# Head attention on eight cores: the context products of two steps issued together

### What is the reference?

```python
h = maximum(layernorm(x), 0)                                   # 1024 x 128
q, k, v = (h @ W split into 8 heads of 16, for W in (Wq, Wk, Wv))
scores = where(adj > 0, q @ k.T / 4, -1e9)                     # 1024 x 1024 a head
ctx = softmax(scores) @ v
x = x + ctx @ Wo + bo
```

### What does the change do?

In `block.tensor`, the context products of step g-1 were issued in step g, behind its second fill. Now every even step from 2 on issues those of steps g-2 and g-1 there, eight behind one another, and an odd step issues none. Behind the last step those of steps 30 and 31 follow. VectorE's and ScalarE's programs are as they were.

```diff
@@ -1180,11 +1180,13 @@
                 scores(g, (2, 3))
                 for use in uses[1:2]:
                     fill(use)
-                if g:
-                    context(g - 1)
+                if g and g % 2 == 0:
+                    for before in (g - 2, g - 1):
+                        context(before)
                 for use in uses[2:]:
                     fill(use)
-            context(HEAD_STEPS - 1)
+            for g in (HEAD_STEPS - 2, HEAD_STEPS - 1):
+                context(g)
```

### What did one profiled run look like?

The page is one execution under the profiler, slowest core; times in us unless marked ns, Lnnn a source line. Parts: engine busy times, 40 slices in busy tenths (PEclk is TensorE's granted clock), DMA queues, the critical chain, the costliest instruction groups (busy, mean ns, idle before and its releaser), DMA issues.

```text
span 314.9 us, 4353 instructions; the slowest of 8 cores (312.6 to 314.9 us)
## 1 busy us (share of the span) xinstructions
PE 295.0 (94%) x1529; PEld 139.2 (44%) x1529; DVE 204.2 (65%) x469; ACT 146.2 (46%) x270; POOL 69.0 (22%) x65
## 2 busy tenths in 40 slices
PE   8898899998998999999999999999998799988994
PEld 3443344445323333434343443432354379653784
DVE  2985627258375889776767689720046988759882
ACT  1406326144344746565656555568523446325450
POOL 1105999993034700000000003000003000120000
PEclk9999999999799999999999999999999999999998
DMA  6999500000014500101010100000000000000000
GB/s 157 328 311 349 201 0 0 0 3 0 0 46 107 126 6 21 28 0 24 4 29 0 28 0 3 0 1 2 1 3 0 0 2 0 0 2 1 0 35 33
DMA packets 6934, 14.59 MB, mean 46 GB/s; under 512 B 1920, under 2 KB 3584, under 8 KB 6912
## 3 DMA queue, kind: packets, MB, share of 16 engines
q1 hardware_dynamic: 6144, 12.73, 13.2%
q0 software_dynamic: 768, 1.57, 2.2%
HBM read 10.58 MB, written 0.52 MB: 35 GB/s over the span
## 4 chain that ended last, share of the span: by engine, by line
PE 76%; DVE 10%; DMA 5%; ACT 4%; issue 2%; SPq 2%; POOL 0%; DVEq 0%
PE banks L1123 9%; PE banks L1302 9%; PE banks L1109 9%; PE banks L1110 8%; PE banks L1047 8%; DMA k_rows<-in_adj 5%; PE banks L953 4%; DVE junk L642 3%; PE banks L1033 2%; PE banks L1058 2%; PE banks L1201 2%; PE banks L963 2%; PE banks L907 2%; PE banks L1270 2%; PE banks L1266 2%
## 5 line engine op out<-in xcount | busy, mean ns | idle before, releaser
L561 DVE CUSTOM_DVE_ANT_0 junk<-banks,noedge 128x1024 bf16<-128x1024 f32 x64 | 77.5, 1223 | 23.5 <-PE banks L1047 18.1
L833 ACT ACTIVATE work<-banks 128x512 f32<-128x512 f32 x128 | 69.2, 595 | 45.1 <-PE banks L1110 45.0
L1109 PE MATMUL banks<-noedge_t,identb_s 128*128 128x512 bf16 x128 | 48.7, 381 | 0.0
L1110 PE MATMUL banks<-q_rows,k_rows 99*128 99x512 bf16 x128 | 48.6, 380 | 0.0
L335 POOL TENSOR_TENSOR rstd<-var,minus_half 128x4 f32<-128x4 f32 x8 | 8.2, 1030 | 164.9 <-DVE var L455 164.9
L1302 PEld LDWEIGHTS banks<-wh,work 128*128 128x128 f32 x256 | 31.7, 191 | 5.9 <-ACT work L888 2.1
L1123 PE MATMUL banks<-work,vp 128*32 128x512 f32 x256 | 34.0, 604 | 0.0
L1302 PE MATMUL banks<-wh,work 128*128 128x129 f32 x256 | 33.2, 278 | 0.4
L1047 PE MATMUL banks<-k_rows,q_rows 96*128 96x512 bf16 x112 | 33.1, 379 | 0.4 <-DVE rowmax L561 0.3
L888 ACT ACTIVATE work<-work 128x512 f32<-128x512 f32 x32 | 19.9, 629 | 19.7 <-DVE work L670 16.5
L670 DVE SCALAR_TENSOR_TENSOR work<-qp,fcol,banks 128x512 f32<-128x512 f32 x32 | 23.1, 743 | 5.2 <-PE banks L1270 4.9
(11 more groups left out here) (163 smaller groups left out, 390.6 us busy)
## 6 DMA issues: line engine op xcount, KB each, us to landing
stage<-in_adj SPq DMA_DIRECT2D x4, 512.0 KB, 10.1
k_rows<-in_adj SPq DMA_DIRECT2D x4, 512.0 KB, 13.8
stage<-in_adj_t SPq DMA_DIRECT2D x4, 512.0 KB, 12.1
k_rows<-in_adj_t SPq DMA_DIRECT2D x4, 512.0 KB, 12.6
q_rows<-qp SPq DMA_DIRECT2D x48, 32.0 KB, 2.0
k_rows<-kp POOLq DMA_DIRECT2D x24, 64.0 KB, 2.9
late_s<-in_late_pack SPq DMA_DIRECT2D x1, 600.0 KB, 15.7
gru_s<-in_gru_pack SPq DMA_DIRECT2D x1, 579.0 KB, 7.2
```

The costliest lines, as they stand in the source:

```text
L561: v.tensor_tensor_reduce(junk[:, n % 2, :], two_banks(bank), noedge[:, t, :], 1.0, LOWEST, ALU.add, ALU.max, rowmax[:, b, at:at + 1]).then ...
L833: a.activation(work[:, n % PROBS, :], psum[:, 4 + n % 3, :], ACT.Exp, scale=HD ** -0.5).then_inc(S["prob_ready"], 1)
L1109: mm(psum[:, 4 + n % 3, :], identb_s[:], noedge_t[:, kt, c], start=True, stop=False)
L1110: mm(psum[:, 4 + n % 3, :], k_rows[0:ROWS + PARTS, head, kt * P:(kt + 1) * P], q_rows[0:ROWS + PARTS, head, c], start=False, stop=True).th ...
```

### How fast was the old version?

| | before |
|---|---|
| time, median of 2 runs | 317.18 us (316.95 to 317.41) |
| the profiled execution's own time | 316.71 us |
| its span | 314.9 us |
| TensorE busy in 170:190 us | 20.00 us of 20.00 |
| VectorE, ScalarE busy in 170:190 us | 15.31, 11.22 us |
| granted TensorE clock from 85 to 250 us | 1.00 |
| L561, row maximum | x64, 1223 ns mean |
| L833, exponential | x128, 595 ns mean |
| L1123, context products | x256, first 109.9 us, last 227.8 us |

### What did the forecast say?

TensorE was taken to bound the head stage; -2.4 + 2.3 + 1.4 + 0.8 + 0.3 = +2.4 us gave 319.6 us, put at 319.2 us as slot stalls may be partly absorbed, range 316.0 to 321.6.

### Did it help?

Run time went up by 0.63%.

| | before | after |
|---|---|---|
| time, median | 316.99 us (16 runs) | 318.99 us (17 runs) |
| ratio after to before | | 1.0063, 95% interval 1.0046 to 1.008 |
| span of the profiled execution | 314.9 us | 317.4 us |
| head stage on core 1 | 124.32 us | 126.13 us |
| TensorE busy in it | 123.66 us | 122.55 us |

A forecast was written before the change was run, and what follows sets the result against it.

The forecast's parts named there:

- The saving: Head stage, fifteen pairs of contexts: each takes 2.00 us against 2.16 for two apart, so 2.4 us gained.
- Steps with max: Steps 5, 9, 13, 17, 21: the third use waits for the first's slot, 0.45 us each, 2.3 us lost.
- Steps with three fills: Steps 1 and 3: three maxima outlast the products once the context leaves, about 0.7 us stall each, 1.4 us lost.
- Steps without fills: Last seven steps: scores wait on slower exponentials with three banks, about 0.25 us in three pairs, 0.8 us lost.
- Other uses: Step 19: a turn there waits some 0.3 us.
- the other side: Whole kernel: lag between engines hides the stalls, only the saving at the changes stays, 314.8 us; no separate chance given.

### Why was the prediction right?

The forecast was +0.6% by the slow side, 319.2 us in a range of 316.0 to 321.6; the kernel took 318.99 us against 316.99, ratio 1.0063. The sign and the size of the whole were right, and so, in the main, was the mechanism of the loss. But several terms of the sum were mis-sized and one was nearly absent, and their errors cancelled: that the forecast is so near is partly luck.

**The main cause.** Taking the contexts out of the odd steps lost more than putting them together gained: 5.4 us against 3.6 in the head stage, and 5.2 of the 5.4 around the odd steps whose row fills or max transposition came to wait for VectorE. A context had stood between two row fills that use the same slot, and covered the time in which VectorE takes the maximum of the first. Without it the second of these fills waits for VectorE: it can start 1.93 us after the first, and TensorE has only 1.57 us of work between them, of which about 0.25 us is the max transposition, which cost 0.01 us directly ahead of a context. In the measured step (17) that lost 0.61 us beyond the context's own time. Over the stage the row fills waited seven times, 3.1 us, where they had waited once, 0.3 us. When the max uses were moved to even steps, beside the pairs, the kernel fell from 318.99 to 314.7 us and its head stage from 126.13 to 121.94, while the same move in the kernel before took the stage only from 124.32 to 123.34. That move takes away the wait for the slot and the transposition's own visit together, so how much each is worth by itself is counted from the trace and not shown by a run.

**The saving.** The prediction put 0.16 us on each of 15 pairs, 2.4 us, from the two contexts at the stage's end, which took 1.91 us to the next product. Pairs within the stage take 1.85, 1.94 with the gap before them, against 1.09 for a lone context; so a pair saves 0.24, 3.6 us in all. This term was too small by a third. The two contexts at the end were a poor model of a pair: the next product there belongs to another stage, and the second context needs exponentials that end only at about the time when it can start. Which of these costs the 0.06 us was not tested. With the two contexts of a pair in the same even steps but not behind one another, the kernel took 321.94 us and the stage 129.12, so being together is worth 3.0 us in all, and 0.24 us in eleven of the fifteen pairs. The Trainium skill, TensorEngine Tiling (Array Packing), Key Properties, says that a change of the tiling mode drains TensorE; this case is in line with it: going into 32-column products and out of them once more costs 0.24 us.

**Steps with max.** The wait of the third fill for its slot was foreseen at 0.45 us in each of five steps (5, 9, 13, 17, 21), 2.3 us. The stretches around them lost 2.57 us in four and 1.09 in the fifth, step 21, 3.7 us in all. The wait itself was foreseen well, 0.36 us in step 17. Two things were missing. The first is that the transposition, which the forecast let pass at its old price, takes 0.24 us more once the context is gone: the forecast counted the wait only from the transposition's end. The second is step 21, where VectorE was already behind with the statistics of the projected rows: before, the context filled part of TensorE's wait, and when it left, a recorded wait of 0.30 us became one of 1.16 us, so nothing of the context's time came back there. Step 21, before and then after:

```profile
191.99 0.60 PE L1047 MATMUL banks<-k_rows,q_rows 96*128 96x512 bf16 x2 [0.30 <-DVE rowmax L561]
```
```profile
189.67 0.60 PE L1047 MATMUL banks<-k_rows,q_rows 96*128 96x512 bf16 x2
189.72 0.87 DVE L591 BATCH_NORM_STATS2 stats<-xs 128x6 f32<-128x128 f32 x4
...
191.16 1.22 DVE L561 CUSTOM_DVE_ANT_0 junk<-banks,noedge 128x1024 bf16<-128x1024 f32 x1
...
192.45 0.60 PE L1047 MATMUL banks<-k_rows,q_rows 96*128 96x512 bf16 x2 [1.16 <-DVE rowmax L561]
```

**Steps with three fills.** Foreseen 0.7 us for each of steps 1 and 3, 1.4 us; the stretches around them lost 1.03 and 0.46, 1.5 us. That the sums agree is luck. The mechanism was as said, but each stall is smaller: in step 1 the third fill starts 0.97 us after the second instead of 0.44, a loss of 0.53 us, and the recorded wait in step 3 is the same, 0.38 us. The rest of the 1.03 was not foreseen: the max of step 2 starts 0.47 us late, as VectorE has not finished what it transposes. After, steps 1 and 2:

```profile
108.02 0.59 PE L1047 MATMUL banks<-k_rows,q_rows 96*128 96x512 bf16 x2
108.99 0.61 PE L1047 MATMUL banks<-k_rows,q_rows 96*128 96x512 bf16 x2 [0.38 <-DVE rowmax L561]
...
111.39 0.38 PE L1110 MATMUL banks<-q_rows,k_rows 99*128 99x512 bf16 x1
112.17 0.22 PE L1053 MATMUL banks<-identb_s,maxpart 128*24 128x128 bf16 x1 [0.40 <-DVE maxpart L615]
```

**Steps without fills.** This term failed. It expected ScalarE's pace, 0.52 us an exponential against 0.44 for the products of a score, to hold TensorE for 0.25 us in three pairs, 0.8 us. The two pairs of steps 27 to 30 lost 0.11 and 0.08 us, and steps 25 and 26 even gained 0.31 beyond the pair's saving, since the max of step 25, which before started 0.32 us late for VectorE (a recorded wait of 0.25 us), came late enough after. Timeline of TensorE after, steps 27 and 28:

```profile
214.28 0.38 PE L1110 MATMUL banks<-q_rows,k_rows 99*128 99x512 bf16 x1
214.61 0.38 PE L1109 MATMUL banks<-noedge_t,identb_s 128*128 128x512 bf16 x1
```

The next score starts 0.33 us after the product before instead of 0.22: 0.11 us is all that TensorE waits there for one of the three banks.

**Other uses.** Foreseen 0.3 us for a turn in step 19; 0.38 us for steps 19 and 23 together.

In sum the forecast was -2.4 + 4.8 = +2.4 us, and the stage shows -3.6 + 5.4 = +1.8. The forecast for the other side, 314.8 us if the waits were hidden, is close to the 314.7 us with the max uses moved, though by chance: the saving in it is 1.2 us too small, and about 1 us of the gain the move brings without pairs as well.

### What carries over to other kernels?

Work between two fills of a double buffer is a cover as well as a cost: before it is bundled elsewhere, count for every gap that it leaves how long the slot's consumer still needs, and what else in the gap shared a change of shape with it. In this stage bundling paid in the steps whose fills did not need the cover, 0.24 us a pair. Moving the max transposition, a small piece of narrow shape that also took a turn in the slots, to the steps with the bundle turned a loss of 1.8 us against single contexts into a gain of 1.4; how much of that the shared shape gave and how much the freed slot was not measured apart. A pattern that repeats does not lose the same in every round: the round in which the consumer is already behind (step 21) loses the whole of what was moved.

### What did the runs show of the hardware that was not expected?

A stationary operand of 24 columns (the max transposition) behind full products costs about 0.25 us, though its own moving side is only 128 long; directly ahead of 32-column products it costs 0.01 us. The four 32-column float32 products of a context together take 0.85 us or a little more, and each separate visit to them 0.23 to 0.24 us on top. Two single contexts that start only 2.4 us apart in one step each take the same 1.00 us to the next start as in the kernel before, where they start 2.8 to 4.9 us apart, so each visit costs the same however soon it follows the last. It is the narrow shape and not the type that shows in the gap before it: float32 products on all 128 columns start 0.22 us after a bf16 product, as another bf16 product would, and a bf16 product of 4 columns 0.31 us after it.
